# A query task's stages over one more pair of steps, later tiles of X loaded behind the third unit, first turned terms stored from ScalarE's queue

## The edit

Each stage of a task but the turning moves one pair of steps ahead where it was in the same pair: VectorE normalises four steps ahead of the turning, ScalarE rounds into a tile of its own (`q_high`) and GpSimd takes the remainder one pair earlier, and ScalarE copies the first term and rounds the remainder in the next pair. GpSimd's last term and the remainder of the next task stand together behind the second move of a pair. The keys of batch 1 are split in units 1 to 4 instead of 0 to 3. Tile 1 of X is loaded and normalised in the block before the units; tiles 2 to 7 are loaded from SyncE's queue behind the loads of the third unit (before: from GpSimd's queue), and their statistics are taken in steps 4 to 7. ScalarE instead of VectorE takes the first turned terms out, and ScalarE's queue instead of SyncE's stores them. The loop with tasks has 8 passes and is followed by 6 steps written out.

```diff
-TASK_LOOPS = (TASKS - QUARTERS - 1) // 3
+TASK_LOOPS = 8
+PLAIN_STEPS = FIRST_STEPS + STEP_UNITS * TASK_LOOPS + STEP_UNITS
...
+        def spread_stats(lo, hi):
+
+            for dst, src in ((q_mean, mv[:, lo:hi, 0:1]), (q_rstd, rstd[:, lo:hi].rearrange("p (t o) -> p t o", o=1))):
+                nc.vector.tensor_copy(dst[:, lo * QUARTERS:hi * QUARTERS].rearrange("p (t q) -> p t q", q=QUARTERS),
+                                      src.to_broadcast([P, hi - lo, QUARTERS])).then_inc(q_stats, 1)
...
-        x_groups = ((1, 4), (4, PAIRS))
-        x_in = [sem(f"x_in{i}") for i in range(len(x_groups))]
+        EARLY_X = 2
+        x_in = sem("x_in")
...
+                sp.dma_start(X[:, 1:EARLY_X], x_tiles[1:EARLY_X].rearrange("t p d -> p t d")).then_inc(x_second, 16)
...
-                for i in range(QUARTERS - 1):
-                    dve.wait_ge(late_turned, i + 1)
-                    v.tensor_copy(firstT[:, i], ltp[i][:, 0:TERMS, :]).then_inc(ev_late, 1)
+                dve.wait_ge(x_second, 16)
+                layer_norm(nc, dve, link, X, (1, EARLY_X), bn, mv, var, std, rstd, newt, var_ready, std_ready, 2)
+                link(v.tensor_scalar(rstd[:, 1:EARLY_X], rstd[:, 1:EARLY_X], float(HD) ** -0.5, None, ALU.mult))
+                spread_stats(1, EARLY_X)
...
+                act.wait_ge(var_ready, 2)
+                nc.scalar.activation(std[:, 1:EARLY_X], var[:, 1:EARLY_X], ACT.Sqrt).then_inc(std_ready, 1)
+                for i in range(QUARTERS - 1):
+                    act.wait_ge(late_turned, i + 1)
+                    nc.scalar.copy(firstT[:, i], ltp[i][:, 0:TERMS, :]).then_inc(ev_late, 1)
...
-        def task_at(i):
-
-            return i // 2 + 1 if 2 * QUARTERS - 2 <= i <= 2 * TASKS - 4 and i % 2 == 0 else None
+        q_normed, q_highed, q_rested, q_second, q_ready = (
+            sem(name) for name in ("q_normed", "q_highed", "q_rested", "q_second", "q_terms_ready"))
+
+        def task_at(i, ahead=0):
+
+            n = (i + ahead) // 2 + 1
+            return n if (i + ahead) % 2 == 0 and QUARTERS <= n < TASKS else None
+
+        def shifted_task(n, m):
+            return None if n is None else STEP_UNITS // 2 * m + n
+
+        task_loop = range(TASK_LOOPS)
+        plain_loop = range(TASK_LOOPS + 1, (NI - FIRST_STEPS) // STEP_UNITS)
+        steps_between = range(PLAIN_STEPS - STEP_UNITS, PLAIN_STEPS)
...
             def rest(n):
-                pool.wait_ge(q_first, n - QUARTERS + 1)
+                pool.wait_ge(q_highed, n - QUARTERS + 1)
+                wait_count(pool, q_ready, n - QUARTERS)
                 carry_wait(pool, carrier)
-                g.tensor_tensor(q_rest[:], q_norm[:], q_terms[:, 0, :], ALU.subtract).then_inc(q_rested, 1)
+                g.tensor_tensor(q_rest[:], q_norm[:], q_high[:], ALU.subtract).then_inc(q_rested, 1)
...
+            def batch(b, x_tile=None, parts=True, more=True, finished=(), opened=(), at=0):
 
                 for u in range(KV_HEADS):
                     n = 2 * KV_HEADS * b + 2 * u
                     move(n, 2 * u % 4)
-                    if u in tasks and u % 2 == 1:
-                        rest(QUARTERS * b + (u + 3) // 2)
                     move(n + 1, (2 * u + 1) % 4)
-                    if u in tasks and u % 2 == 1:
+                    if u in finished:
                         last_term(QUARTERS * b + (u + 3) // 2)
-                    for part in ((0,), (1, 2), (3,), (4, 5))[u] if parts and u < 4 else ():
+                    if u in opened:
+                        rest(QUARTERS * b + (u + 5) // 2)
+                    for part in ((0,), (1, 2), (3,), (4, 5))[u - at] if parts and at <= u < at + 4 else ():
                         split(pool, carrier, b + 1, part)
                         if part in (0, 3, 5):
...
-            every = range(KV_HEADS)
+            odd = range(1, KV_HEADS, 2)
             store_first(pool, 1)
             store_first(pool, 2)
-            for group, (lo, hi) in enumerate(x_groups):
-                pool.dma_start(X[:, lo:hi], x_tiles[lo:hi].rearrange("t p d -> p t d")).then_inc(x_in[group], 16)
             load_ctx(pool, 1)
-            batch(0, tasks=every[5:])
-            batch(1, tasks=every)
+            batch(0, finished=odd[2:], opened=odd[1:], at=1)
+            batch(1, finished=odd, opened=odd)
             with pool.Fori(1, 3) as bb:
-                batch(2 * bb, bb - 1, tasks=every)
-                batch(2 * bb + 1, tasks=every)
-            batch(6, 2, tasks=every)
-            batch(7, tasks=every[:4])
+                batch(2 * bb, bb - 1, finished=odd, opened=odd)
+                batch(2 * bb + 1, finished=odd, opened=odd)
+            batch(6, 2, finished=odd, opened=odd)
+            batch(7, finished=odd[:2], opened=odd[:1])
...
-            for n in range(1, QUARTERS):
-                store_terms(sp, firstT[:, n - 1], n, first_q_stored[n - 1])
-                if n == 1:
-                    load(sp, 0, 2, 2, True)
+            load(sp, 0, 2, 2, True)
+            sp.dma_start(X[:, EARLY_X:], x_tiles[EARLY_X:].rearrange("t p d -> p t d")).then_inc(x_in, 16)
...
-                late = slice(1, PAIRS)
-                for t in {(2, 0): (1, 2), (2, 1): (3, 4), (3, 0): (5, 6), (3, 1): (7,)}.get((k, h), ()):
-                    if t == x_groups[0][0] or t == x_groups[1][0]:
-                        dve.wait_ge(x_in[0 if t == x_groups[0][0] else 1], 16)
+                late = slice(EARLY_X, PAIRS)
+                for t in {(4, 0): (2,), (4, 1): (3,), (5, 0): (4, 5), (5, 1): (6,), (6, 0): (7,)}.get((k, h), ()):
+                    dve.wait_ge(x_in, 16)
                     link(v.bn_stats(bn[:, t, :], X[:, t, :]))
-                if (k, h) == (3, 1):
-                    for t in range(1, PAIRS):
+                if (k, h) == (6, 0):
+                    for t in range(EARLY_X, PAIRS):
                         last = v.bn_aggr(mv[:, t, :], bn[:, t, :])
                     link(last)
                     v.tensor_scalar(var[:, late], mv[:, late, 1], EPS, None, ALU.add).then_inc(q_var, 1)
-                if (k, h) == (4, 0):
+                if (k, h) == (7, 0):
...
             def norm_queries(n):
 
-                wait_count(dve, q_ready, n - QUARTERS)
+                wait_count(dve, q_rested, n - QUARTERS)
...
+                    step(i, i, (i - 5) // 2, task=task_at(i, 4), ahead=i < FIRST_STEPS)
...
-            def first_terms(n):
+            def high(n):
                 act.wait_ge(q_normed, n - QUARTERS + 1)
-                a.copy(q_terms[:, 0, :], q_norm[:]).then_inc(q_first, 1)
-
-            def second_terms(n):
+                wait_count(act, q_second, n - QUARTERS)
+                a.copy(q_high[:], q_norm[:]).then_inc(q_highed, 1)
+
+            def terms(n):
                 act.wait_ge(q_rested, n - QUARTERS + 1)
+                wait_count(act, q_turned, n - QUARTERS)
+                a.copy(q_terms[:, 0, :], q_high[:])
                 a.copy(q_terms[:, 1, :], q_rest[:]).then_inc(q_second, 1)
...
-                    if task is not None:
-                        first_terms(task)
                     if known(k - 1):
                         for chunk in range(5):
                             exp(i - 1, k - 1, chunk)
-                    if task is not None:
-                        second_terms(task)
+                    if made is not None:
+                        terms(made)
+                    if opened is not None:
+                        high(opened)
...
+                         passed=0, made=task_at(i, 1), opened=task_at(i, 3))
+                    if i == FIRST_STEPS - 2:
+                        act.wait_ge(q_var, 1)
+                        a.activation(std[:, EARLY_X:], var[:, EARLY_X:], ACT.Sqrt).then_inc(q_std, 1)
...
+            for n in range(1, QUARTERS):
+                store_terms(act, firstT[:, n - 1], n, first_q_stored[n - 1])
+            steps_unrolled(range(1, FIRST_STEPS))
```

More of the change, by code:

```diff
@@ L1113, in phase_cross_attention @@
         pv_done = sem("pv_done")
-        q_evac = sem("q_evac")
+        q_evac, q_stats = sem("q_evac"), sem("q_stats")
         q_stored = [sem(f"q_stored{i}") for i in range(3)]
@@ L1203, in phase_cross_attention @@
             k_halves = (slice(0, K_HALF), slice(K_HALF, CTX_LEN))
-            x_first = sem1("x_first")
+            x_first, x_second = sem1("x_first"), sem1("x_second")
             first_in = [sem1("first_in0"), sem1("first_in1")]
@@ L1352, in phase_cross_attention @@
         q_terms = sb("q_terms", [P, TERMS, P], BF16)
+        q_high = sb("q_high", [P, P], BF16)
         scores = ps("scores", [P, 4, 512])
@@ L1366, in phase_cross_attention @@
         stored = [sem(f"out_stored{i}") for i in range(3)]
-        q_chain, q_stats, q_turned = sem("q_chain"), sem("q_stats"), sem("q_turned")
+        q_chain, q_turned = sem("q_chain"), sem("q_turned")
         q_var, q_std = sem("q_var"), sem("q_std")
-        q_normed, q_first, q_rested, q_second, q_ready = (
```

(83 more changed lines are left out.)

## What the kernel has to compute

```python
x = x + cross_attention(layernorm(x), ctx, ctx, mask)   # 16 batches, 64 rows, 1601 keys, 8 KV heads, 4 query heads each, width 16
x = x + latent_attention(layernorm(x), ...)
x = x + ffn(layernorm(x), ...)

def cross_attention(q, k, v, mask):
    scores = einsum('bsgrd,btgd->bgrst', q, k) / sqrt(16) + mask
    return einsum('bgrst,btgd->bsgrd', softmax(scores), v)
```

## Where the time went without the edit

| what | before |
|---|---|
| time, median of 3 runs | 1894.98 us (1889.89 to 1896.54) |
| the profiled execution's own time | 1895.82 us |
| its span | 1894.2 us |
| busy share of TensorE, VectorE, ScalarE, GpSimd | 95%, 68%, 45%, 36% |
| TensorE busy in 80 to 120 us, 320 to 360 us, 440 to 480 us | 39.09, 35.51, 38.97 us of 40 |
| granted TensorE clock, 40 to 80 us, 200 to 280 us, 320 to 480 us | 0.91, 0.96, 1.00 |
| ScalarE idle ahead of rounding the remainder (L1761), all waiting for GpSimd's L1407 | 48.1 us in 28 |
| longest wait of TensorE for GpSimd's shifted scores, 520 to 880 us | 0.7 us |

### Its profile

One profiled execution on the slowest core, in us unless ns is written; L12 is line 12 of the kernel. 1 busy time (PEld: TensorE's weight loads), 2 busy tenths in 40 slices (PEclk: granted clock), 3 DMA queues, 4 the chain that ended last, 5 costly groups with the idle time before them and its releaser, 6 DMA issues. The chain is left out here.

```text
span 1894.2 us, 46801 instructions
## 1 busy us (share of the span) xinstructions
PE 1805.6 (95%) x16577; PEld 1151.9 (61%) x16577; DVE 1291.8 (68%) x2141; ACT 854.9 (45%) x1884; POOL 687.4 (36%) x749
## 2 busy tenths in 40 slices
PE   3899999999999999998999999999999999999998
PEld 2666666667677667776465566556556556544545
DVE  4667667666666666666377777777777775599875
ACT  3666666666666666666333333333333333221111
POOL 5577877777777777754000000000000000000000
PEclk9999999999999999998999999999999999999999
DMA  6344444445444434432311111111111111000000
GB/s 178 106 134 126 119 112 128 128 124 138 122 123 120 122 111 117 111 90 61 148 40 37 33 36 37 36 33 40 34 33 39 37 28 35 1 1 6 11 11 17
DMA packets 172736, 140.38 MB, mean 74 GB/s; under 512 B 121734, under 2 KB 142470, under 8 KB 172678
## 3 DMA queue, kind: packets, MB, share of 16 engines
q1 hardware_dynamic: 166198, 105.86, 21.4%
q0 software_dynamic: 6480, 33.81, 5.3%
HBM read 104.64 MB, written 34.16 MB: 73 GB/s over the span
## 5 line engine op out<-in xcount | busy, mean ns | idle before, releaser
L1632 DVE CUSTOM_DVE_ANT_0 shift<-scores,maskrow 128x1601 f32<-128x1601 f32 x256 | 467.7, 1827 | 308.9 <-PE scores L1522 308.0
L1736 ACT ACTIVATE probsT<-tring 128x512 f32<-128x512 f32 (+1 forms) x896 | 444.1, 571 | 142.0 <-PE tring L1551 122.9
L1396 POOL TENSOR_SCALAR shift<-shift,negmax 128x1601 f32<-128x1601 f32 x256 | 411.4, 1610 | 206.4 <-DVE negmax L1632 203.3
L527 PE MATMUL rope_ps<-xT,wslot 128*128 128x512 f32 x1024 | 466.2, 598 | 1.5 <-DVE out_ps L626 1.5
L1551 PE MATMUL tring<-ident,shift 128*128 128x128 f32 x3072 | 399.6, 279 | 13.6 <-POOL shift L1396 7.7
L1551 PEld LDWEIGHTS tring<-ident,shift 128*128 128x128 f32 x3072 | 334.8, 142 | 59.1 <-issue 20.2
L527 PEld LDWEIGHTS rope_ps<-xT,wslot 128*128 128x128 f32 x1024 | 184.4, 190 | 200.5 <-issue 198.1
L508 POOL COPY vpair<-vnat 64x32 f32 (+1 forms) x256 | 53.5, 209 | 671.2 <-PE out_ps L563 624.5
L1522 PE MATMUL scores<-kslot,qslot 96*128 96x512 bf16 (+1 forms) x1024 | 220.5, 338 | 24.2 <-DMA qslot<-q_stackT 8.4
L1565 PE MATMUL opsum<-probsT,vslot 128*17 128x256 f32 x3072 | 188.2, 384 | 0.6 <-issue 0.6
L647 DVE COPY qb<-rope_ps 64x512 f32<-64x512 f32 x128 | 88.9, 694 | 145.0 <-PE rope_ps L527 143.9
(11 more groups left out here) (186 smaller groups left out, 1944.4 us busy)
## 6 DMA issues: line engine op xcount, KB each, us to landing
kparts_scratch<-kpart POOLq DMA_DIRECT2D x48, 400.2 KB, 5.0
kslot<-kparts_scratch SPq DMA_DIRECT2D x126, 150.1 KB
wslot<-in_wq_rope SPq DMA_DIRECT2D x64, 256.0 KB, 2.7
vslot<-in_ctx_v SPq DMA_DIRECT2D x128, 110.5 KB, 2.6
kslot<-kparts_scratch SPq DMA_DIRECT2D x126, 100.1 KB
kfull<-in_ctx_kT POOLq DMA_DIRECT2D x15, 800.5 KB, 8.2
kslot<-kparts_scratch SPq DMA_DIRECT2D x126, 50.0 KB
qslot<-qparts_scratch SPq DMA_DIRECT2D x124, 48.0 KB
```

The lines of the kernel that those rows point to most:

```text
L527: last = nc.tensor.matmul(rope_ps[half][:], wslot[s][:, ch, :], xT[:, ch, half * 512:(half + 1) * 512], start=(ch == 0), stop=(ch == DC - 1))
L1396: g.tensor_scalar(shift[j][:, 0:CTX_LEN], shift[j][:, 0:CTX_LEN], -1.0, negmax[:, j:j + 1], ALU.mult, ALU.add).then_inc(moved, 1)
L1632: v.tensor_tensor_reduce(out=shift[j][:, 0:CTX_LEN], in0=sc_flat[:, 0:CTX_LEN], in1=maskrow[:], scale=-1.0, scalar=3.0e38, op0=ALU.add, op ...
L1736: a.activation(dst, src, ACT.Exp).then_inc(exped, 1)
```

## Measured

Run time stayed within half a per cent, down by 0.42%.

The changed kernel takes 1887.62 us (median of 14 runs, 1882.77 to 1889.89) against 1895.88 us before (14 runs): ratio 0.9958, 95% interval 0.9949 to 0.9967, so it is faster by 0.3 to 0.5%. The prediction was 1875 us, with a range of 1864 to 1887 us. The profiled execution of after took 1889.89 us, its span is 1888.3 us.

What follows compares the result with a forecast made beforehand. TensorE was taken to bound the kernel over the cross attention; 12.5 (waits) + 2 (clock) + 7 (start) - 1.5 (layer norm) = 20 us off 1895 gave 1875 us, 8 in 10 between 1864 and 1887 us.

Steps and rivals of the forecast that it cites:

- the start: At the kernel's start, moving the X load and SyncE's stores away saves half of TensorE's 14.5 us of query waits, 7 us.
- The first step that failed: Query tasks, about 30 to 410 us: ScalarE stands for GpSimd's late remainder; making it one pair earlier saves 11 to 14 us.
- The second step that failed: Query tasks: ScalarE no longer waits within the pair, so 11 to 14 us are saved, entered as 12.5 us.
- The term for the clock: Granted clock, 0.96 between 200 and 280 us where the waits are: 1 to 3 us saved, entered as 2 us.
- The first wait for queries: At the start TensorE waits 8.40 us for the queries of unit 1, while SyncE's stores stand in its loads' way.
- The second layer norm ahead of the barrier: At the start, a cost of about 1.5 us against the gain.
- The 18 stores on ScalarE's queue: At the start, 18 times 0.63 us, from 15 to about 26.5 us, still ahead of the first exponential at 31.62 us.
- ScalarE's additional copy: In 28 tasks, an extra copy of some 0.3 us each, said to be off the path.
- the slow case: ScalarE's issues, X load and GpSimd's 0.5 us delay per task cost time, nothing gained at start: about 1903 us; slower 0.03.
- the waits for shifted scores: TensorE waits 7.7 us between 120 and 880 us; behind 440 us, single waits of up to 0.8 us.

## Review

### Why the prediction was wrong

It had the direction right and the size wrong: 20 us forecast, about 8 us measured. The main cause is GpSimd, which in the changed kernel comes late to the fifth unit of a batch (a unit is a batch and a KV head, counted here from 0): TensorE waits 2.0 us for it and then mostly runs at its lower clock. With one split operation of GpSimd moved a unit later the changed kernel takes 1868.49 us instead of 1887.62 us. Of the 8.3 us that the change gives, about 4 come from the start and the rest from the stretch with query tasks.

The first step that failed was the reading of the 14.2 us for which TensorE waited for exponentials. The prediction laid them to ScalarE standing in its queue for GpSimd's remainder (48.1 us in all) and took them, with the clock, to be saved by making the remainder a pair earlier. The cause was VectorE's normalising of a task's queries: 0.38 us when GpSimd is idle, 2.6 to 4.1 us in nine of the 28 tasks, while GpSimd runs on without a gap. It delayed ScalarE's rounding ahead of the exponentials and VectorE's own next maximum. With the rounding alone moved behind the exponentials the kernel before took 1891.62 us (ratio 0.9989, interval up to 1.0001) and TensorE waited 9.4 us for VectorE's maxima instead. With the normalising alone done by ScalarE, and the remainder as late as ever, the waits for exponentials fell from 14.2 to 0.2 us and the time to 1881.02 us. The rows to see it in were there, a wait of ScalarE and the group of the normalising (busy us, mean ns) in the kernel before:

```profile
ACT q_terms L1757 <- DVE q_norm L1695: 28.1, 10, 3.4
```

```profile
L1695 DVE TENSOR_SCALAR q_norm<-X,q_mean,q_rstd 128x128 f32 (+1 forms) x28 | 40.5, 1445 | 0.0
```

ScalarE's wait of 28.1 us for the normalised queries stands ahead of the exponentials, that of 48.1 us for the remainder behind them, and the mean of 1445 ns stands against the 0.38 us that a normalising takes alone. The waits for exponentials did go, as forecast, but not by the step forecast: the change also puts the rounding behind the exponentials, and no normalising takes over 1.26 us any more. The prediction counted on neither. The Trainium skill (SBUF — State Buffer, Who interferes with whom) says that a VectorE `tensor_scalar` can enter a mode with two ports, of which one is shared with GpSimd, and that whoever comes second "fully blocks" for the whole instruction of the other. The trace agrees that it blocks; but the 4.08 us span two moves and a cast of GpSimd and not one instruction.

The second step that failed was to let the saved waits count in full. The waits for exponentials go, but GpSimd is then late itself. This is the main cause of what is missing: from the second move of a batch to its fifth unit GpSimd has seven moves (subtractions of the maximum), six operations of key splits, three stores and the two operations of two tasks, without a wait for another engine (26.9 us, from 141.42 to 168.36 us in one batch), and TensorE waits 2.0 us for its first move of the fifth unit. TensorE's waits for GpSimd between 120 and 440 us rise from 3.0 to 9.8 us. With one split operation of 1.7 us moved a unit later, with the store behind it, these waits vanish and the changed kernel takes 1868.49 us, 19 us less. Part of that is older than the change: 5.7 us are won in the batches without tasks, where TensorE waited 0.7 us each, and with the normalising on ScalarE the wait was 1.3 us. The change adds about 0.7 us to the wait in each of four batches, and in three of them the clock falls behind it, some 1.3 us each; my estimate from these is 6.7 us. The stretch with tasks (unit 8 to 62) gave 5.5 us; with the 6.7 us it would have given 12.2 us, in the range of 11 to 14 us that was forecast for the waits. In the 0.7 us a wait of 0.23 us for the last term ahead of each remainder is seen, twice in four units; that this explains it was not tested. The order of the two operations is not it: with both ahead of the second move of a pair the kernel took 1887.79 us.

The term for the clock was wrong in sign. 1 to 3 us were to come back; the granted clock from 120 to 440 us is 0.98 after and 0.99 before, with three falls after and two before. Behind the 2.0 us wait, 12 transposes take 2.63 instead of 1.52 us, so that a pair of units takes 16.28 us where 12.75 us and the wait would make 14.7 us.

The start was near in sum: 7 less 1.5 us were forecast, 4.3 us are there when unit 8 starts, and with the start alone undone the kernel takes 1891.83 us, 4.2 us more. Its parts were not as told. The first wait for queries fell by 1.5 us only (8.40 to 6.92 us), the second went whole (6.14 us; it was that of unit 3, not 2). The stores were not ahead of the load that the first wait stood for: in the kernel before SyncE issued that load at 20.69 us and its first store at 22.79 us. What made the load slow stays open. The second layer norm ahead of the barrier cost nothing that shows: the first maximum starts at 17.48 us, before at 17.36 us. What the prediction missed is that the statistics and the root of the later tiles move to steps in which TensorE is the limit. Of the 8.8 us won by unit 6, 4.5 us are lost again by unit 8; up to 3.4 us of that had been paid earlier in the kernel before (two waits of 1.53 and 1.87 us ahead of unit 6). The 18 stores on ScalarE's queue took 14.24 us instead of 11.3 us, but the first exponential is not later.

That ScalarE's additional copy, 0.29 us in each of 28 tasks, lies off the path was right: no wait for ScalarE is left between 120 and 440 us. The price of the slow case, about 1903 us, does not follow from the one price it names: 0.5 us in each of 28 tasks is 14 us. And the waits for shifted scores behind 440 us are of up to 0.7 us, not 0.8 us.

Last, the attention ends 10.4 us earlier in the profiled execution and the kernel only 5.9 us (the medians differ by 8.3 us). About 3.7 us go at one place of the next phase, the first products of the latent attention, whose code is unchanged. TensorE's timeline there, before and after:

```profile
932.38 7.13 PE L527 MATMUL rope_ps<-xT,wslot 128*128 128x512 f32 x16 [1.49 <-DVE out_ps L626]
```

```profile
922.15 10.07 PE L528 MATMUL rope_ps<-xT,wslot 128*128 128x512 f32 x16 [2.27 <-DVE out_ps L627]
```

The wait ahead of them is 0.8 us longer, and the 16 products take 2.9 us more, with a granted clock of 0.50 from 924 to 928 us. Why the wait differs stays open. The profiled execution of after is also the slowest of its 14 runs, 2.3 us above their median, so a typical run may lose less than this one.

### What to carry to other kernels

Before a wait is laid to an engine, look on which side of the blocked work in that engine's queue it stands, and compare the mean of an operation with its shortest: here a mean of 1445 ns for an operation of 0.38 us was a stall inside the instruction, which no line of that engine's own waits shows. An engine that is 36% busy over the kernel can still be the limit for 27 us in a batch of 52 to 55 us; before work is moved about, add up what it must do in the stretch in which it has no gap. And work that is hidden in the start's waits for data is not free once it is moved behind them.

### What the runs showed of the hardware

A VectorE instruction from SBUF to SBUF was held not only for the GpSimd instruction under way but up to 4.08 us, to the end of a row of three, while in the changed kernel, beside the same kind of row, it got in after the first (1.26 us). In the kernel before, too, three normalisings of 0.61 or 0.62 us got in between two GpSimd operations in a row. What decides this is not settled.

The length of a wait alone does not tell whether TensorE's clock falls. Behind 2.0 us of waiting for GpSimd it fell in three batches of the changed kernel and not in a fourth (pairs of 16.3 and of 14.94 us); behind 1.33 us, in the run with the normalising on ScalarE, 12 transposes kept their 1.52 us. In the kernel before, behind waits of 2.4 us for exponentials, the granted clock fell twice (0.50 from 220.8 and from 275.4 us) and twice it did not (1.00 behind 163.3 and behind 330.8 us).
